# Block 1 of a four-block network: low parts of the shared expert made on GpSimd, a ring of selections halved, weight pieces split and stored earlier

### What is the reference?

```python
# attention of block 1: 16 heads of 8, relative positions in a window of 128
content = jnp.einsum('bhik,bhjk->bhij', q, k) / scale
rp = jnp.einsum('bhik,rk->bhir', q, Wr) + br
pos = jnp.take_along_axis(rp, broadcast(offsets), axis=-1)
out = jnp.einsum('bhij,bhjk->bhik', softmax(content + pos), v)
# feed-forward of block 1: 8 experts choose 256 of 2048 tokens each, and one shared expert
probs = softmax(einsum('gsd,de->gse', x, gate))
scores, token_idx = top_k(flat_probs, k=256)
tok = flat_x[token_idx]
h = gelu(einsum('ecd,edh->ech', tok, W1) + b1)
scaled = (einsum('ech,ehd->ecd', h, W2) + b2) * scores[..., None]
routed = zeros.at[token_idx].add(scaled)
shared = gelu(x @ Ws1 + bs1) @ Ws2 + bs2
x = x + attention(xn) + routed + shared
```

### What was edited?

In `choose_and_share` GpSimd makes the tails of the shared weights, of the token rows and of the hidden units, which VectorE made; ScalarE copies the transposed rows out of PSUM a second time, for GpSimd to read, and TensorE's next transposes wait for that copy and not for the tail. In `gathered_experts` the ring of selections has 4 places (8 before), the transposes of the made rows stand after 5 gathered tiles (4 before), VectorE makes 6 selections (8 before) ahead of the rows, and the spreads of the pass before stand behind the got tail. In `attend` GpSimd splits a piece without waiting for the shifted queries of the group before, and SyncE stores pieces at steps 4 and 7 of their own group (at step 7, and at step 2 of the next group, before).

```diff
@@ -954,6 +954,7 @@
         shared = two_parts(M, "b1f_shared", [P, 2, per, P])
         scaled = M.sb("b1f_scaled", [P, 3, QW])
         out = two_parts(M, "b1f_out", [P, out_ring, QW])
+        raw_rows = M.sb("b1f_raw_rows", [P, 2, QW])
         count_ps = M.ps("b1f_count_ps", [P, WAYS, EXPERTS1])
         larger_ps = M.ps("b1f_larger_ps", [P, EXPERTS1])
         place_ps = M.ps("b1f_place_ps", [P, TILES, EXPERTS1])
@@ -970,6 +971,29 @@
                     sp.dma_start(to, array).then_inc(S.fetched, 16)
                 sp.wait_ge(S.fetched, 16 * len(fetch))
 
+            @block.gpsimd
+            def _(pool):
+                pool.wait_ge(S.w_headed, 1)
+                pool.tensor_tensor(shared.tail[:], u.raw[:], shared.head[:].bitcast(F32), ALU.subtract) \
+                    .then_inc(S.w_tailed, 1)
+                def tail_rows(n):
+                    pool.wait_ge(S.x_copied, 2 * (n + 1))
+                    pool.tensor_tensor(rows.tail[:, 4 * n:4 * n + 4].rearrange("p t d -> p (t d)"),
+                                       raw_rows[:, n % 2],
+                                       rows.head[:, 4 * n:4 * n + 4].rearrange("p t d -> p (t d)")
+                                       .bitcast(F32), ALU.subtract).then_inc(S.x_tailed, 1)
+                tail_rows(0)
+                for n in range(n_units):
+                    if n % 2 == 0 and n // 2 + 1 < QUARTERS:
+                        tail_rows(n // 2 + 1)
+                    pool.wait_ge(S.headed, n + 1)
+                    if n >= out_ring:
+                        pool.wait_ge(S.y_added, n - out_ring + 1)
+                    pool.tensor_tensor(out.tail[:, n % out_ring], scaled[:, n % 3],
+                                       out.head[:, n % out_ring].bitcast(F32), ALU.subtract) \
+                        .then_inc(S.tailed, 1)
+                pool.wait_ge(S.x_tailed, QUARTERS)
+
             @block.tensor
             def _(pe):
                 def count(r):
@@ -982,7 +1006,7 @@
 
                 def turn_rows(n):
                     if n:
-                        pe.wait_ge(S.x_tailed, n)
+                        pe.wait_ge(S.x_copied, 2 * n)
                     for j in range(4):
                         ins = pe.transpose(turned[:, cols(j, P)], xn[:, cols(4 * n + j, P)], K.ident[:])
                     ins.then_inc(S.x_turned, 1)
@@ -1057,8 +1081,11 @@
                 act.activation(shared.head[:], u.raw[:], ACT.Copy).then_inc(S.w_headed, 1)
                 def copy_rows(n):
                     act.wait_ge(S.x_turned, n + 1)
+                    if n >= 2:
+                        act.wait_ge(S.x_tailed, n - 1)
                     act.activation(rows.head[:, 4 * n:4 * n + 4].rearrange("p t d -> p (t d)"), turned[:],
                                    ACT.Copy).then_inc(S.x_copied, 1)
+                    act.activation(raw_rows[:, n % 2], turned[:], ACT.Copy).then_inc(S.x_copied, 1)
                 copy_rows(0)
                 for n in range(n_units):
                     if n % 2 == 0 and n // 2 + 1 < QUARTERS:
@@ -1082,20 +1109,6 @@
                     dve.scalar_tensor_tensor(out=x[:, cols(i, QW)], in0=y_ps[:, i % 2],
                                              scalar=u.b2[:, 0:1], in1=x[:, cols(i, QW)], op0=ALU.add,
                                              op1=ALU.add).then_inc(S.stored, 1)
-
-                def tail_rows(n):
-                    dve.wait_ge(S.x_copied, n + 1)
-                    dve.tensor_tensor(rows.tail[:, 4 * n:4 * n + 4].rearrange("p t d -> p (t d)"), turned[:],
-                                      rows.head[:, 4 * n:4 * n + 4].rearrange("p t d -> p (t d)")
-                                      .bitcast(F32), ALU.subtract).then_inc(S.x_tailed, 1)
-
-                def tail(n):
-                    dve.wait_ge(S.headed, n + 1)
-                    if n >= out_ring:
-                        dve.wait_ge(S.y_added, n - out_ring + 1)
-                    dve.tensor_tensor(out.tail[:, n % out_ring], scaled[:, n % 3],
-                                      out.head[:, n % out_ring].bitcast(F32), ALU.subtract) \
-                        .then_inc(S.tailed, 1)
 
                 chain(dve.memset(best[:], 2.0 ** -126))
                 for r in range(rounds):
@@ -1110,15 +1123,6 @@
                     dve.tensor_tensor(above[:], probs[:].unsqueeze(2).to_broadcast(
                         [P, TILES, WAYS, EXPERTS1]), tried[:].unsqueeze(1).to_broadcast(
                         [P, TILES, WAYS, EXPERTS1]), ALU.is_ge).then_inc(S.compared, 1)
-                    if r == 0:
-                        dve.wait_ge(S.w_headed, 1)
-                        dve.tensor_tensor(shared.tail[:], u.raw[:], shared.head[:].bitcast(F32),
-                                          ALU.subtract).then_inc(S.w_tailed, 1)
-                    elif r <= QUARTERS:
-                        tail_rows(r - 1)
-                    for n in (2 * (r - 2), 2 * (r - 2) + 1):
-                        if 0 <= n < n_units:
-                            tail(n)
                     if r in (6, 8, 10):
                         store((r - 6) // 2)
                     dve.wait_ge(S.counted, r + 1)
@@ -1147,7 +1151,6 @@
                 dve.tensor_tensor(ranks[:], place_ps[:], kept[:], ALU.add).then_inc(S.rank_ready, 1)
                 dve.wait_ge(S.rank_ready, 1)
                 dve.wait_ge(S.kept_done, 2)
-                dve.wait_ge(S.x_tailed, QUARTERS)
                 dve.wait_ge(S.stored, QUARTERS)
 
 
@@ -1171,8 +1174,8 @@
     per = HIDDEN1 // P
     duos = EXPERTS1 // 2
     chunks = SLOTS1 // P
-    s_ring, t_ring = 8, scatter.shape[1]
-    turned_at = 4
+    s_ring, t_ring = 4, scatter.shape[1]
+    turned_at = 5
     pass_tiles = 4 * 2 * chunks
     with ExitStack() as ctx:
         M = Memory(nc, ctx)
@@ -1472,13 +1475,13 @@
                 weight_tails(1)
                 selections(0, 12, TILES)
                 for p in range(duos):
-                    if p:
-                        spreads(p - 1, 0)
                     dve.wait_ge(S.gathered, TILES * (p + 1))
                     dve.wait_ge(S.got_headed, p + 1)
                     dve.tensor_tensor(got.tail[:].rearrange("p e s -> p (e s)"), got_ps[:],
                                       got.head[:].rearrange("p e s -> p (e s)").bitcast(F32),
                                       ALU.subtract).then_inc(S.got_tailed, 1)
+                    if p:
+                        spreads(p - 1, 0)
                     scores(p)
                     if p:
                         spreads(p - 1, 1)
@@ -1490,11 +1493,11 @@
                         spreads(p - 1, 3)
                     if p + 1 < duos:
                         weight_tails(2 * p + 2)
-                        selections(p + 1, 0, s_ring)
+                        selections(p + 1, 0, turned_at + 1)
                     make_rows(2 * p)
                     make_rows(2 * p + 1)
                     if p + 1 < duos:
-                        selections(p + 1, s_ring, TILES)
+                        selections(p + 1, turned_at + 1, TILES)
                         weight_tails(2 * p + 3)
                 for m in range(2 * chunks):
                     spreads(duos - 1, m)
@@ -2082,8 +2085,6 @@
                             pool.tensor_scalar(k_op[:, g % K_RING, kind], k_op[:, g % K_RING, 0],
                                                extra[:, 1 + kind:2 + kind], None, ALU.add) \
                                 .then_inc(S.k_kinds, 1)
-                        if g:
-                            pool.wait_ge(S.less_ready, half * g)
                         for n in pieces_of(g):
                             split_piece(n)
                     pool.wait_ge(S.k_kinds, 2 * GROUPS)
@@ -2335,12 +2336,11 @@
                             skewed = bass.AP(place.tensor, place.offset + P - 1,
                                              [[QW - 1, P], [P * QW, 2], [1, BAND]])
                             sp.dma_start(band[:, r % BANDS], skewed).then_inc(band_loaded[r % 2], 16)
-                        ready = pieces_of(t // QT)[0:1] if t % QT == QT - 1 else \
-                            pieces_of(t // QT - 1)[1:2] if t % QT == 2 and t >= QT else []
-                        for n in ready:
-                            store_piece(n)
-                            if n + 2 < len(places):
-                                load_piece(n + 2)
+                        if t < STEPS and t % QT in (4, 7):
+                            for n in pieces_of(t // QT)[t % QT // 5:t % QT // 5 + 1]:
+                                store_piece(n)
+                                if n + 2 < len(places):
+                                    load_piece(n + 2)
                     sp.wait_ge(S.piece_stored, 32 * len(places))
 
             @block.vector
```

### What does the profiler show before the change?

One profiled execution on the slowest core, in us unless ns is written; L12 is line 12 of the kernel. 1 busy time (PEld: TensorE's weight loads), 2 busy tenths in 40 slices (PEclk: granted clock), 3 DMA queues, 4 the chain that ended last, 5 costly groups with the idle time before them and its releaser, 6 DMA issues. The chain is left out here.

```text
span 3801.0 us, 104697 instructions
## 1 busy us (share of the span) xinstructions
PE 3267.7 (86%) x41905; PEld 2167.6 (57%) x41905; DVE 2902.3 (76%) x5729; ACT 2319.0 (61%) x4442; POOL 1505.4 (40%) x877
## 2 busy tenths in 40 slices
PE   5669768888886958999999999999999976998998
PEld 3347532333334726777777777777777753222785
DVE  6958747777746868888888888888888846886685
ACT  3437526777763326777777777777767732555572
POOL 4820003232210007776776777777777610000000
PEclk8879868999997969999999999999999976999899
DMA  1000038888831202332332332332332212000000
GB/s 40 0 7 6 9 131 288 280 273 287 270 127 51 68 34 64 91 97 61 91 99 61 91 93 64 87 98 64 91 92 67 60 28 77 22 24 12 15 16 12
DMA packets 188654, 327.72 MB, mean 86 GB/s; under 512 B 38651, under 2 KB 78588, under 8 KB 185476
## 3 DMA queue, kind: packets, MB, share of 16 engines
q1 hardware_dynamic: 184996, 304.93, 27.0%
q10 hardware_dynamic: 3168, 16.02, 1.4%
HBM read 126.93 MB, written 93.36 MB: 58 GB/s over the span
## 5 line engine op out<-in xcount | busy, mean ns | idle before, releaser
L2861 POOL TENSOR_TENSOR b2f_norm<-b2f_norm,b2f_minus_half 128x16 f32<-128x16 f32 x192 | 556.3, 2922 | 272.2 <-DVE b2f_norm L3244 272.2
L2919 PE MATMUL b2f_q_ps<-b2f_wqkv,b2f_x_parts 128*128 128x512 f32 x1152 | 325.5, 418 | 26.4 <-POOL b2f_x_parts L2893 8.6
L2255 ACT ACTIVATE b1a_weights<-b1a_b_ps 128x512 f32<-128x512 f32 x512 | 277.2, 596 | 38.9 <-PE b1a_b_ps L2180 36.9
L2851 POOL TENSOR_TENSOR b2f_q<-b2f_q,b2f_q_part 128x1024 f32<-128x1024 f32 x96 | 227.9, 2374 | 173.6 <-DVE b2f_q_part L3234 173.5
L2393 DVE TENSOR_REDUCE b1a_tops<-b1a_a_ps 128x1 f32<-128x512 f32 (+3 forms) x512 | 244.6, 502 | 20.7 <-PE b1a_a_ps L2136 19.0
L2919 PEld LDWEIGHTS b2f_q_ps<-b2f_wqkv,b2f_x_parts 128*128 128x128 f32 x1152 | 205.3, 191 | 85.1 <-issue 23.8
L2255 ACT ACTIVATE b3a_weights<-b3a_b_ps 128x512 f32<-128x512 f32 (+3 forms) x384 | 161.2, 502 | 137.5 <-PE b3a_b_ps L2190 136.3
L3243 DVE TENSOR_REDUCE b2f_norm<-xn 128x16 f32<-128x1024 f32 x192 | 234.2, 1220 | 12.0 <-ACT xn L3113 5.1
L2263 ACT ACTIVATE b1a_e_sb<-b1a_e_ps 128x512 f32<-128x512 f32 x256 | 153.0, 597 | 137.4 <-PE b1a_e_ps L2122 135.3
L3131 ACT ACTIVATE b2f_prob<-b2f_even_ps,b2f_bias,b2f_norm 128x64 f32<-128x64 f32 x768 | 232.6, 451 | 2.7 <-DVE b2f_bias L3260 2.5
L3131 ACT ACTIVATE b2f_prob<-b2f_odd_ps,b2f_bias,b2f_norm 128x64 f32<-128x64 f32 x768 | 232.7, 445 | 0.9 <-issue 0.3
(11 more groups left out here) (570 smaller groups left out, 8933.7 us busy)
## 6 DMA issues: line engine op xcount, KB each, us to landing
b2f_values<-b2f_v_rows SPq DMA_DIRECT2D x1534, 64.0 KB, 2.0
position_scratch<-b1a_e_sb SPq DMA_DIRECT2D x128, 512.0 KB, 5.0
b1a_band<-position_scratch SPq DMA_DIRECT2D x128, 384.0 KB
b2f_wqkv<-wqkv_parts ACTq DMA_DIRECT2D x10, 1024.0 KB, 9.6
b1a_piece<-in_b2f_wqkv SPq DMA_DIRECT2D x24, 384.0 KB, 6.1
wqkv_parts<-b1a_piece_head SPq DMA_DIRECT2D x24, 384.0 KB, 4.7
wqkv_parts<-b1a_piece_tail SPq DMA_DIRECT2D x24, 384.0 KB, 5.5
b2f_turn<-in_c_rotary SPq DMA_DIRECT2D x6, 1024.0 KB, 5.2
```

The costliest lines, as they stand in the source:

```text
L2255: act.activation(weights[:, s % P_RING, c, lo:QW], b_room(s, c)[:, lo:QW], ACT.Exp).then_inc(S.exps_ready, 1)
L2851: pool.tensor_tensor(G.q[:, g % 2], G.q[:, g % 2], G.q_part[:], ALU.add) \
L2861: pool.tensor_tensor(part, part, G.minus_half[:, 0:HEADS], ALU.pow) \
L2919: ins = pe.matmul(ps, a, weights(b), start=(n == 0), stop=(n == 2))
```

### What were the times without the change?

| | |
|---|---|
| time, median of 3 runs | 3802.75 us (3797.81 to 3811.27) |
| profiled execution: time / span | 3802.75 us / 3801.0 us |
| busy PE / DVE / ACT / POOL | 86% / 76% / 61% / 40% |
| mean granted clock of TensorE | 0.928 |
| `choose_and_share`, on the timeline | 1149.5 to 1212.8 us |
| `gathered_experts`, on the timeline | from 1214.1 us |

### Faster or slower?

Run time went up by 0.59%.

The changed kernel takes 3823.75 us (median of seven runs, 3822.09 to 3833.31) against 3802.75 us before: ratio 1.0059, 95% interval 1.0047 to 1.007. It is slower by 21 us, a small difference but clear of the noise. The profiled execution took 3834.24 us, longer than any of the seven, with a span of 3832.5 us (before 3801.0 us).

The account below looks back on a forecast made before the run. The prediction took VectorE to bound the choosing stage and TensorE to be what the attention scores wait for. Choosing -15, gathering +11 and attention 0 summed to -4 us: 3799 us, range 3787 to 3812.

Parts of the forecast that it names:

- Attention, 0 us: Attention of block 1: scores wait for TensorE, none for a band load, splitting is off the path; earlier piece changes 0 us.
- The named risk: Gather gaps drop TensorE's clock, earlier stores delay bands: half the saving goes, 8 to 10 us added, about 3820 us; slower 0.07.
- Choosing, -15 us: Choosing stage, block 1: tails on GpSimd remove TensorE's wait, at most 7 x 2.33 = 16 us; copies cost 1 us.
- Gathering, +11 us: Gathering stage, block 1: three passes each lose 1.4 us to fewer early selections and 2.2 us to later spreads.

### Why was the prediction wrong?

The forecast was 3799 us, in a range from 3787 to 3812, and no real difference; the kernel takes 3823.75 us against 3802.75, a ratio of 1.0059, and lies outside the range. Three terms made the sum: -15 us for the choosing stage, +11 for the gathering stage, 0 for the attention.

**Attention, 0 us: the step that failed; it measured +24 us (623.6 to 647.3) in the profiled executions.** The prediction took the splitting of the weight pieces on GpSimd as off the path and concluded that an earlier piece changes nothing. That nobody waits for an operation tells what making it faster is worth, not what it disturbs. The deleted wait looked like an order for the data alone, but it kept GpSimd's split apart in time from VectorE's shift chain. Without it, the split's 1.80 us subtraction runs beside instructions of the chain that need 0.2 us, and the small one is held until the large one is done: a subtraction of 48 columns that takes 0.22 us at most before takes up to 1.83 in the changed kernel, and all nine held instructions end within 0.1 us of GpSimd's. TensorE then stands idle for 1.7 to 3.0 us, in eight of the nine, for what VectorE makes behind the chain, and its granted clock falls to 0.50 (1.2 GHz) behind each: 48 us at that level between 610 and 1110 us of the timeline, where the kernel before has 14. The groups of eight steps in which it happens last 36.0 to 38.4 us (the last group, behind which the pipeline drains, 34.0); the others, the first apart, last 33.5 to 33.8. The thirteen groups from the third to the fifteenth take 465.8 us in place of 446.8, which is 19 of the 24 us.

How these 24 us divide between TensorE's idle time and its lower clock no run separates.

Which group is hit goes by when GpSimd's first subtraction of the group starts: 14.7 to 17.5 us behind the group's first step in the nine that are hit, 10.9 to 13.7 us in those that are not (the first group, which has no chain, apart). In the groups that are not hit the chain's first subtraction starts at 15.7 to 16.5 us. In the kernel before, GpSimd's subtractions start before 9 us or after 22 us, clear of the chain.

Not every hold costs. Before the change GpSimd's key operands already held copies of the chain to as much as 1.00 us, and the kernel with both attention edits taken back has such copies of up to 1.06 us in the shortest attention of all, 620.2 us. Yet one group of the kernel before with a copy of 1.00 us lasts 37.2 us. What decides it at that size these runs do not show.

**This is the main cause, and it was shown from both sides.** The kernel before with nothing but that wait deleted is slower by 0.52% (interval 0.26 to 0.79%), its attention takes 644.6 us against 623.6, and the same pair of instructions stands in its trace. The changed kernel with the split cut from 768 to 64 columns, all stores kept, is back at 1.0012 (0.9994 to 1.003), with an attention of 625.7 us and no chain subtraction above 222 ns. With both attention edits taken back the changed kernel measures 1.002 (1.0004 to 1.0037).

**The named risk: gaps in the gather drop TensorE's clock, and earlier stores hold up the queue of the bands, 3820 us.** The time was nearly hit, but by luck. The risk's own terms (half of the 15 us saved, 11 us, and 8 to 10 on top) come to 3814 to 3816 us, and neither half of it came about. In the gathering stage the granted clock was 0.93 after and 0.91 before. And in the changed kernel the stores are no cause: SyncE never waits there for a piece, with only GpSimd's wait deleted and the stores in their old places the loss stands, and with the stores in their new places and the split short it is gone. But the schedule isn't free. The kernel before with only the stores moved takes 1.82% more, and the changed kernel with only the wait put back 1.98% more. The store then stands at the head of SyncE's queue before its data is made: 67.3 us of waits in 13 stores between 640 and 1180 us, and the query operands behind it come late; VectorE stands idle 39.5 us in nine waits ahead of the sums that read a band. The early split is what makes the early store possible, at the price of the collision.

**Choosing, -15 us: right mechanism, wrong size; it measured -8.9 us (62.9 to 54.0).** The waits of up to 3.1 us that VectorE had ahead of its tails did leave the path, as was said. The mis-sized term is TensorE's idle time before the counts: the prediction let 7 x 2.33 = 16 us of it go, but it fell only from 26.9 to 21.5 us. GpSimd's tails meet VectorE's comparison of probabilities with thresholds: 4 of the 11 take 2.2 to 2.35 us where 1.22 is normal. The small threshold operations take up to 1.25 us where 0.2 is normal, and GpSimd's own hidden-unit tails 1.52 us on average where 1.27 is their shortest. With most of those tails cut to 64 columns, and the attention as before, the stage takes 48.3 us in one execution, against 54.6 with wide tails, and TensorE's idle time falls to 17.0 us. So about 6 us of the saving, by that one execution, were lost to this meeting of the two engines.

**Gathering, +11 us: right in mechanism, a little low in size; it measured +10.4 us (148.5 to 158.9) in this pair of traces.** With six selections made ahead in place of eight, in a ring of four, TensorE waits 2.39 us for a selection in each of three passes, 1.9 more than before, where 1.4 were forecast. The scatter matrices of the pass before, made behind the low part of the gathered rows, make it wait 2.42 to 2.46 us where 2.2 were forecast. Together the new waits are 13.1 us. That the stage difference came so near to 11 is partly chance: the stage takes 142.8 to 148.5 us in three traces with the old code and 158.9 to 162.3 in five with the new, about 15 us more on average. No run separates the ring from the number made ahead. So the two stages alone did not save the 4 us of the forecast: with the attention as before the kernel was 0.2% slower.

The Trainium skill has this collision on the page "SBUF — State Buffer", section "Who interferes with whom": VectorE and GpSimd share a pair of SBUF ports, which one of them holds for a whole instruction, and a VectorE instruction with two SBUF inputs contends with a GpSimd instruction that reads SBUF. The trace agrees: a subtraction of the chain that needs 0.22 us, started at 733.55 us, ends at 735.37, GpSimd's at 735.30, while the sums that read a score from PSUM keep their mean of 444 ns (445 before). The trace also shows copies and casts of the chain held, with one SBUF input each, up to 1.80 us. The same page's section "Summary: rules for kernel authors" says that in such a pair the second to issue blocks fully until the first is done, and to schedule the one that is off the critical path. Here the second to issue was the chain on the path, by 0.05 us.

### What carries over to other kernels?

Before a wait is deleted because its data isn't needed, or work is moved to GpSimd because that engine is free, look at what VectorE does in those microseconds. If its instructions work on SBUF and lie on the path, each can grow to the length of GpSimd's: here subtractions and comparisons with two SBUF operands did, and copies and casts with one. The minimum, median and maximum of a tile show it where the mean does not. Price the meeting by the critical engine's idle time and its slower steps behind, not by the held time alone; 1.0 to 1.6 us of holding made a group 2.4 to 4.8 us longer here. A store placed in an in-order queue needs its data made by then; move the maker and the store together, and measure each alone before calling either free.

### What did the runs show of the hardware that was not expected?

- A VectorE subtraction of 128x48 took 0.22 us alone and 1.82 to 1.83 us beside a 1.80 us GpSimd subtraction of 128x768; a copy of 128x16 (0.17 us) took up to 1.80 us beside the same, and up to 1.00 us beside a GpSimd instruction of 2.85 us that reads one tensor and a column of scalars, in the kernel before already. A comparison of 128x1024 took 1.22 us alone and up to 2.35 us beside GpSimd's 128x512 tails.
- The holding goes both ways: GpSimd's 128x512 subtraction took 1.27 to 2.25 us in the changed kernel's hidden-unit tails.
- The 254 ns reductions in the same chain (128x96 to 128x16) never took more than 256 ns, in any of the eight traces; one in the changed kernel, at 732.75 us, ran beside a GpSimd conversion of 0.82 us.
- With 0.97 us of TensorE work in 4 us, the granted clock of the next 4 us was 0.50, although TensorE was busy all of them; in the 4 us behind those it was 0.86.
- Stores moved ahead in an in-order queue without their maker cost more than three times the collision: a ratio of 1.0182, or 69 us, against 1.0052, or 20 us.
